# A new order of steps on four engines in a pipelined decoder kernel

## The diff under test

Only the lists change; no step is edited. On TensorE the first two gate and up products (`b_gu0`, `b_gu1`) move from the end of a trip to the start of the next, beside `b_gu2` and `b_gu3`, and `a_lb10` goes with them. The last norm of the output (`c_ln3` on GpSimd, `c_y4` on VectorE) gets a lag of 3. `a_qk` comes before the last levels; `a_qkv0` comes before the first scores product; the transposes of the probabilities run in the order 1, 2, 0, 3 and the gates of the output 1, 0. On ScalarE the copies of the probabilities come behind the squares of both output halves. On GpSimd the two output scales (`a_osc0`, `a_osc1`) stand next to each other, and the mask step comes a trip earlier.

```diff
-    pe="a_la11@1 b_gu2@2 b_gu3@2 a_lb11@1 a_la20@1 b_dn0@2 a_lb20@1 a_la21@1 b_dn1@2 a_lb21@1 a_la30@1 a_xT "
-       "b_k@2 a_ba a_la31@1 a_lb30@1 a_lb31@1 b_y1T@2 a_qk@1 a_pa@1 b_q@2 a_pb@1 c_s a_mt@1 a_vT1@1 c_pT0 "
-       "a_sz0@1 a_qkv0 c_pT1 a_o0@1 a_sz1@1 a_qkv1 c_pT2 c_pT3 a_o1@1 c_pv c_R a_z0 a_z1 c_xo a_qkv2 a_qkv3 "
-       "c_y2T a_ss c_h c_c0 c_lg c_c1 a_dec0 a_st c_wT a_kk c_spread a_dec1 c_pj0 b_oT0 c_pj1 b_oT1 b_w0 "
-       "b_w1 a_la00 b_cT a_la01 a_vT0 a_lb00 b_v b_x2T a_lb01 a_la10 b_router b_gu0 b_gu1 a_lb10".split(),
-    act="b_oT1@2 b_sum@2 b_cT@2 b_x2T@2 b_rl@2 b_sg0@2 a_sum a_mix3@1 b_rt@2 b_sg1@2 a_xT a_ba b_y1T@2 a_zf@1 "
-       "b_q@2 a_zo@1 c_exp0 a_mt@1 c_exp1 a_sz0@1 c_exp2 a_qkv0 a_o0@1 c_exp3 a_sz1@1 c_pT0 c_pT1 a_qkv1 "
-       "a_o1@1 c_R a_ln a_z0 a_mix0 a_mix1 a_z1 a_sq a_qkv2 c_y2T c_h a_qkv3 c_lt a_st a_seg c_c0 c_wT c_c1 "
-       "c_te a_dec0 a_dec1 b_oT0 a_mix2".split(),
-    dve="a_la20@1 a_xn b_ys0@2 a_la21@1 a_lb20@1 b_ys1@2 a_lb21@1 a_la30@1 a_la31@1 b_y1@2 a_lb30@1 a_lb31@1 "
-       "b_k@2 a_pa@1 a_score@1 c_max0 c_max1 a_low@1 c_max2 a_u1@1 c_max3 a_conv00 a_conv01 a_conv02 c_pT0 "
-       "c_pT1 c_rec a_core0@1 a_conv10 a_conv11 c_ao a_conv12 a_core1@1 c_sum2 c_y2 a_conv20 a_conv21 "
-       "a_conv22 c_lb c_route a_ss a_conv30 c_gc0 c_gc1 c_weight a_lower a_init c_sum3 b_hid a_la00 c_y3 "
-       "b_x2 a_la01 a_lb00 a_lb01 b_v a_conv31 a_u0 c_y4 b_top a_la10 a_conv32 a_lb10 a_la11 b_act0 b_act1 "
-       "a_lb11".split(),
-    pool="b_mask@2 b_rd@2 b_rt@2 a_x b_ln0@2 a_osc0@1 a_ga b_y1b@2 a_osc1@1 c_ln1 c_rx c_y2b a_g c_sig a_sc "
-       "c_ln2 b_rs b_xh a_rq c_ln3 a_xr".split(),
+    pe="a_lb10@1 a_la11@1 b_gu0@2 b_gu1@2 a_lb11@1 a_la20@1 b_gu2@2 b_gu3@2 b_dn0@2 a_la21@1 a_lb20@1 a_xT "
+       "b_dn1@2 b_k@2 a_qk@1 a_lb21@1 a_la30@1 a_ba a_la31@1 a_lb30@1 a_lb31@1 b_y1T@2 a_pa@1 b_q@2 a_pb@1 "
+       "c_s a_mt@1 a_vT1@1 a_qkv0 a_sz0@1 c_pT1 a_sz1@1 c_pT2 c_pT0 a_o0@1 a_qkv1 c_pT3 a_o1@1 c_R a_z1 c_pv "
+       "a_z0 c_xo a_qkv2 a_qkv3 c_y2T a_ss c_h a_st c_c0 c_lg a_dec0 c_c1 c_wT a_kk c_spread a_dec1 c_pj0 "
+       "b_oT0 b_oT1 c_pj1 b_w0 b_w1 a_la00 b_cT a_la01 a_lb00 a_vT0 b_v b_x2T a_lb01 a_la10 b_router".split(),
+    act="b_sum@2 b_cT@2 b_x2T@2 b_rl@2 b_sg0@2 b_rt@2 a_sum b_sg1@2 a_xT a_ba a_mix3@1 b_y1T@2 a_zf@1 b_q@2 "
+       "a_zo@1 c_exp0 a_mt@1 c_exp1 c_exp2 a_sz0@1 a_qkv0 a_sz1@1 c_exp3 a_o0@1 a_qkv1 a_o1@1 c_pT1 c_pT0 "
+       "c_R a_ln a_mix0 a_z1 a_mix1 a_z0 a_sq a_qkv2 c_y2T a_st c_h a_qkv3 c_lt c_c0 a_seg c_te c_wT c_c1 "
+       "a_dec0 a_dec1 b_oT0 b_oT1 a_mix2".split(),
+    dve="a_la11@1 a_lb10@1 a_la20@1 a_lb11@1 b_act0@2 a_xn a_conv32@1 b_act1@2 b_ys0@2 a_la21@1 a_lb20@1 "
+       "b_ys1@2 a_lb21@1 a_la30@1 a_la31@1 b_y1@2 a_lb30@1 a_lb31@1 a_pa@1 b_k@2 a_score@1 c_max0 c_max1 "
+       "a_low@1 c_max2 a_u1@1 c_max3 a_conv00 c_pT0 a_conv01 a_conv02 c_rec c_pT1 a_conv10 a_conv11 "
+       "a_core0@1 a_conv12 c_ao a_core1@1 c_sum2 c_y2 a_conv20 a_conv21 a_ss c_lb a_conv22 c_route a_conv30 "
+       "c_gc0 c_weight c_gc1 c_y4@3 a_lower a_init c_sum3 b_hid a_la00 c_y3 b_x2 a_la01 a_lb00 b_v a_la10 "
+       "a_lb01 a_u0 b_top a_conv31".split(),
+    pool="b_rd@2 c_ln3@3 b_rt@2 a_x b_ln0@2 a_ga a_rq@1 b_y1b@2 a_osc0@1 a_osc1@1 a_g c_ln1 c_rx c_sig c_y2b "
+       "a_sc c_ln2 b_rs b_mask b_xh a_xr".split(),
```

## What the kernel has to compute

```python
x = _layernorm(x + _L0_attn_ref(x, ...))             # zrms, qkvz, causal conv + silu, gated delta rule,
                                                     # W_out, router, top 2 of 8 experts (silu(gate) * up, down)
x = _layernorm(x + _L0_xattn_ref(x, ctx, ctx, ...))  # 16 heads of 16, masked softmax
x = _layernorm(x + _L0_ffn_ref(x, ...))              # gelu gate, top column, gelu columns, projection, layer norm
```

## Where the time went without the edit

| | before |
|---|---|
| median of 3 runs | 2269.97 us (2269.26 to 2271.44) |
| span of the profiled execution | 2267.6 us |
| TensorE matmul busy | 2108.4 us (93%) |
| VectorE busy | 1704.1 us (75%) |
| ScalarE busy | 1397.1 us (62%) |
| GpSimd busy | 833.0 us (37%) |
| chain of waits: TensorE, VectorE, ScalarE, GpSimd | 46%, 25%, 18%, 6% |

### One profiled run, no edit

How to read it: one execution, slowest core, us unless ns; L and a number is a source line. 1 busy time by engine, 2 the same in 40 slices (tenths; PEclk the granted TensorE clock), 3 DMA queues, 4 the chain that set the end, 5 groups by cost and what they waited for, 6 DMA issues and landing times.

```text
span 2267.6 us, 81281 instructions
## 1 busy us (share of the span) xinstructions
PE 2108.4 (93%) x33098; PEld 1786.0 (79%) x33130; DVE 1704.1 (75%) x5291; ACT 1397.1 (62%) x4262; POOL 833.0 (37%) x1845
## 2 busy tenths in 40 slices
PE   4899999999999999999999999999999999999976
PEld 3688888788888888888888788878888878887864
DVE  4577777777777777878777778777778777777743
ACT  3575556776556776555776555776555776555642
POOL 3333334433334433334433334433334433334421
PEclk8799999999999999999999999999999999999997
DMA  6000000000000000000000000000000000000000
GB/s 226 7 2 10 10 10 9 9 3 10 10 10 9 10 2 10 10 10 10 9 2 10 10 10 10 9 2 10 10 10 10 9 2 10 10 10 10 7 4 3
DMA packets 25795, 30.66 MB, mean 14 GB/s; under 512 B 9264, under 2 KB 22592, under 8 KB 24656
## 3 DMA queue, kind: packets, MB, share of 16 engines
q1 hardware_dynamic: 25424, 25.46, 3.5%
HBM read 21.25 MB, written 4.19 MB: 11 GB/s over the span
## 4 chain that ended last, share of the span: by engine, by line
PE 46%; DVE 25%; ACT 18%; POOL 6%; issue 5%; DVEq 0%; POOLq 0%
PE bank_b L644 10%; ACT prob L934 6%; PE bank_a L464 5%; PE bank_b L746 5%; PE bank_b L652 5%; DVE acc L1021 5%; PE bank_a L546 4%; DVE u L1097 3%; DVE y1p L1150 3%; PE bank_a L536 3%; DVE diag L1057 2%; POOL ostat L1387 2%; DVE bn L1109 2%; ACT L862 2%; DVE kkT L1038 2%
## 5 line engine op out<-in xcount | busy, mean ns | idle before, releaser
L1021 DVE SCALAR_TENSOR_TENSOR acc<-ypad,convw,acc 128x128 f32<-128x128 f32 x1536 | 469.5, 376 | 111.2 <-ACT acc L823 111.2
L464 PE MATMUL bank_a<-xnT,wqkvz 128*128 128x128 f32 x2048 | 250.9, 279 | 25.0 <-DVE u L1097 25.0
L464 PEld LDWEIGHTS bank_a<-xnT,wqkvz 128*128 128x128 f32 x2048 | 240.6, 195 | 37.5 <-issue 37.5
L1433 POOL TENSOR_SCALAR lnv<-mv 128x1 f32<-128x1 f32 x128 | 24.6, 193 | 603.3 <-DVE mv L1111 600.7
L1387 POOL TENSOR_TENSOR ostat<-ostat 128x4 f32<-128x4 f32 x64 | 52.6, 822 | 488.4 <-ACT gseg L888 488.4
L934 ACT ACTIVATE prob<-bank_b,nmax 128x128 f32<-128x128 f32 x512 | 182.4, 382 | 4.4 <-DVE nmax L1171 1.8
L815 ACT ACTIVATE xnT<-bank_a 128x256 f32<-128x256 f32 x32 | 12.3, 385 | 231.3 <-PE bank_a L451 231.3
L536 PE MATMUL bank_a<-zblk,kkT 32*32 32x32 f32 x8192 | 122.9, 195 | 31.8 <-DVE zblk L1081 19.3
L823 ACT ACTIVATE acc<-bank_a,convw 128x128 f32<-128x128 f32 x512 | 148.2, 398 | 0.0
L536 PEld LDWEIGHTS bank_a<-zblk,kkT 32*32 32x32 f32 x8192 | 98.9, 106 | 51.2 <-issue 50.1
L746 PE MATMUL bank_b<-y2T,wc 128*128 128x128 f32 x1024 | 133.1, 285 | 0.0
(11 more groups left out here) (253 smaller groups left out, 5626.9 us busy)
## 6 DMA issues: line engine op xcount, KB each, us to landing
xin<-in_x_dram SPq DMA_DIRECT2D x32, 128.0 KB, 2.2
cin<-in_ctx_dram SPq DMA_DIRECT2D x32, 128.0 KB, 2.0
out_dram<-yout SPq DMA_DIRECT2D x32, 128.0 KB, 2.9
wqkvz<-in_wqkvz_dram SPq DMA_DIRECT2D x6, 512.0 KB, 6.7
wout<-in_wout_dram SPq DMA_DIRECT2D x1, 1024.0 KB, 9.4
wg<-in_wg_dram SPq DMA_DIRECT2D x1, 1024.0 KB, 11.1
wu<-in_wu_dram SPq DMA_DIRECT2D x1, 1024.0 KB, 13.1
wd<-in_wd_dram SPq DMA_DIRECT2D x1, 1024.0 KB, 14.6
```

What stands on the lines that cost most here:

```text
L464: last = mm(A[bank][:, b * P:(b + 1) * P], wqkvz[:, c, o:o + P], xnT[:, c, :], start=(c == 0), stop=(c == KC - 1))
L1021: stt(acc[:, c, :], ypad[:, c, k:k + P], convw[:, c, k:k + 1], acc[:, c, :], ALU.mult, ALU.add).then_inc(conv.sem, 1)
```

## Measured

About level: a run takes 0.30% less time than it did.

The changed kernel takes 2263.14 us (median of 20 runs, 2252.68 to 2273.8) against 2269.57 us of the kernel before (20 runs, 2265.97 to 2274.4). The ratio is 0.9970, 95% interval 0.9959 to 0.9982. That is 6.4 us less where 24 us less were forecast. The two profiled executions lie further apart (spans of 2267.6 and 2255.0 us), because the changed kernel's was one of its faster ones. The changed kernel also spreads over 21 us from run to run. The kernel before spreads over 8 us.

The account below looks back on a forecast made before the run. The prediction took TensorE, busy nearly all of each 67.32 us batch, as the bound. Gaps removed less new waits gave 1.05 us, less 0.3 us left 0.75 us a batch, 24 us in all: 2246 us, range 2228 to 2270 us.

Parts of the forecast that it names:

- the gaps it named: TensorE's idle times: 0.59 us before a level product, 0.75 us before the probabilities' first transpose, 0.76 us before the third projection group.
- the sum is one of gaps, times 32 batches: Whole kernel: work stays the same, so the gain is TensorE idle time removed from a 67.32 us batch, times 32.
- 0.3 us before a level product: Gate and up products behind the first level products cover VectorE's tail; 0.3 us of the 0.59 us idle time is kept.
- 0.75 and 0.76 us as gone: A projection fills 0.75 us before the probabilities' first transpose; earlier core scaling removes 0.76 us before the third projection group.
- waits of 0.7 and 0.4 us: New TensorE waits: about 0.7 us for VectorE's lower-score copy, some 0.4 us before the values product for ScalarE's probability copies.
- the 1.05 us that it states: At the third projection group: gaps removed and new waits together make it about 1.05 us earlier.
- 0.3 us given back: Right after the third projection group: some 0.3 us comes back because ScalarE hands over the transposed normed rows late.
- 0.75 us a batch: Whole batch: the gain left after the give-back is 0.75 us, 24 us in all.
- The last norm a trip later is off the path: Output's last norm: running it a trip later is off the path; no size given.
- fill and drain change little: Start and end of the kernel: fill and drain change by 2 us at most.

## Looking back

### Why the prediction was wrong

The forecast was 24 us less, 2246 us. Measured were 6.4 us less, 2263.14 us. The direction was right, and so were most of the gaps it named. What the kernel loses beside the gaps was not in the sum at all.

**Main cause.** In the changed kernel TensorE runs out of instructions: it stops inside steps, mostly every fourth trip and for up to 1.95 us, until a 16 KB packet of its instruction queue has landed, and behind these stops and some other thin stretches its clock falls to half. In the profiled execution the stops inside steps are 15.7 us, and TensorE runs 41.0 us at 1.2 GHz. By a straight line through the trip lengths the stops cost 19 us and the slow clock 17 us; together they make up the 36 us by which its 28 steady trips exceed 28 undisturbed ones. The kernel before loses 12 us in its long trips, with 5.4 us of such stops, and never runs at half clock there. With only the first two gate and up products back at the end of the trip the stop in `a_la11` was gone and the kernel took 2245.62 us: that part of the change costs 17.5 us. The profiled executions of the two show 4.5 us of it; the rest lies between runs that have no trace.

**Step by step.**

- *"The change removes and adds no work, so the sum is one of gaps, times 32 batches."* This is the step that failed. It took one trip (67.32 us) for all, put the stops of the instruction supply at nothing, and took a clock of 2.4 GHz for granted. The clock fell in ten steady places where it had never fallen before, and the stops grew from 5.4 to 15.7 us. The trace of before had a hint: its trips were 66.9, 67.3 and 68.5 us long, each fourth was a long one, and in the long ones TensorE stopped for up to 0.94 us inside a step.
- *The terms and their sum.* The prediction kept 0.3 us before a level product, took 0.75 and 0.76 us as gone and added waits of 0.7 and 0.4 us. That makes 0.71 us, not the 1.05 us that it states, and with 0.3 us given back 0.41 us a batch, 13 us in all, not 0.75 us and 24 us. TensorE's idle time in an undisturbed trip fell by 0.39 us (from 2.57 to 2.18 us), close to 0.41 us, but in part by luck: the 0.3 us did not come back, and the two waits were 0.22 us longer.
- *The gate and up products cover VectorE's tail; of 0.59 us of idle time 0.3 us is kept.* The wait of the level product for VectorE went from 16.9 us in 28 trips to 5.5 us at its successor, 0.2 us a trip. But the credit belongs to the score product `a_qk`: with it put back alone the wait was 17.3 us again and the kernel took 2269.31 us. The gate and up products were credited wrongly, and they are the part that costs.
- *New waits of 0.7 and 0.4 us for the lower scores and the probability copies.* Measured 0.82 and 0.50 us, a little more.
- *The 0.76 us before the third projection group goes.* Right: that group starts with no idle time, right behind the output product.
- *0.3 us comes back where ScalarE hands over the transposed rows.* It did not. The product that needs them starts at 1161.07, as soon as the one before it is through.
- *0.75 us a batch.* The undisturbed trip became 1.2 us shorter (67.32 to 66.10 us), which over 32 trips would be 39 us. That it is more than forecast was not foreseen: besides the 0.39 us of idle time, TensorE's busy time fell by 0.83 us, from 64.75 to 63.92 us, with the same instructions. The ends of matmuls are modelled in this view and reach over the next start, so a short wait can lie inside busy time; that the 0.83 us is such waits is inferred, not shown.
- *The last norm a trip later is off the path, fill and drain change little.* Its effect on time was not tried alone. The loads of x, ctx and mask now come within 1 us of each other; with ctx and mask held back some 15 us the stop stayed and the kernel took 2260.48 us, so that burst is not the cause.

**How sure the cause is.** Two things show that the stops wait for instructions. First, with 16 matmuls and 16 weight loads more at the very start the stops came exactly 16 matmuls sooner, and the kernel took 2276.06 us (3.2 us of the 12.9 us more lie at the start, the rest is in steady trips that hold the same instructions). So they are bound to places in the stream. Second, the profiles hold each packet of the instruction queue. The steady parts of the kernel before, the changed one and six variants of them have 122 stops of over 0.25 us inside a step, and each ended 1.20 to 1.65 us after such a packet had landed. Where the packet landed 1.8 us ahead of the matmul in question (at 844.58 in the changed kernel), there was no stop and no fall of the clock. In each of the 122 the packet started 0.7 to 4.3 us after TensorE had begun the instruction 256 places ahead of the stop, by the recorded instructions. The queue moved 264 packets of 16 KB in both kernels, and the trace records 67,580 instructions of TensorE and its sequencer, where 264 times 256 is 67,584. A trip is thus 8.25 packets, and the pattern returns every fourth trip. The Trainium skill (Runtime: NRT & Kernel Launch, section Instruction fetch mechanics) says that an engine's sequencer fetches its instructions in 16 KiB blocks of 256 over a DMA queue of its own, which the packets agree with. It also says that this is hidden behind the time to issue them. Here it isn't: the stops reach 1.95 us. Why a packet starts up to 2 us earlier in one trip than in another is open.

Why there: a level product is 64 instructions in 0.28 to 0.37 us, a gate product 32 in 1.87 us. The kernel before has 3.7 us of gate products between `b_router` and `a_lb10`. The changed one issues seven level products between 1108.1 and 1115.1 with only short steps between them. Moving the two gate products that way in the kernel before brought the stop, of 0.71 to 1.26 us, and 27.3 us at half clock (2307.3 us in all, about 14 us of it a wait for VectorE, which may have had a part in the falls of the clock).

The fall of the clock behind a stop is seen in the changed kernel and also, with the two gate products moved in the kernel before and TensorE kept waiting for VectorE, behind an idle time of 3.20 us. The Trainium skill (TensorE: Matmul & The Clock Gate, section What's actually happening) says that the clock is gated by how busy TensorE has recently been. The traces agree: in the steady trips of the changed kernel TensorE was idle or on small products before each fall. The clock also goes with the spread. Over the 20 runs time and mean granted clock (0.961 to 0.974, median 0.968) lie on a line of 14.7 us for each 0.01, with a correlation of -0.97. Extended to the 0.981 of the kernel before, that line would give 2243 us; this is an estimate beyond the runs.

Still open is what decides which of the thin stretches loses the clock. Stops of 0.45 to 0.73 us in the changed kernel were not followed by a fall, and four falls came behind the last levels, three of them with no stop of the supply. With `b_gu0` and `b_gu1` back the profiled execution, its slowest of four, still had 44.4 us at half clock, behind the later levels, and putting `a_qk` back did not remove such dips.

### What to carry to other kernels

Once an engine is busy nearly all the time, sum gaps over several trips, not one: a trip time that comes back every fourth trip is a sign that the position in the instruction stream matters, and that sign can be read in the profile of before. Stops in the middle of a step, each ending just behind the landing of a packet of the instruction queue, show it directly. Count instructions per microsecond as well as work. Many small matmuls in a row can empty TensorE's supply, and long products between them give it time; and an idle time of 1.4 us on TensorE can cost as much again in clock. When two orders differ by half a per cent, shift the stream by a few instructions before believing either: here 16 products' worth at the start moved the same steady trips by 0.5 us each.

### What was not expected of the hardware

A stop of 1.4 us, far shorter than a trip, was followed by 3.4 us at 1.2 GHz, and a gate product took 3.50 instead of 2.05 us. Adding 32 instructions to a stream of some 67,600 raised the time at half clock from 41.0 to 71.7 us. TensorE resumed only 1.20 to 1.65 us after the instruction packet had landed, in all 122 stops. And the profile's word for "waits for nothing visible" covered both a stop of the instruction supply and, at `a_lb10`, 3.20 us of waiting for VectorE; only the place inside a step, the packets of the instruction queue, or the other engine's timeline tells them apart.
